# Matmuls on zeros with 32 partitions and 32 columns of the array, in an attention and FFN kernel

## The diff under test

The zero matmuls now multiply a 32x32 corner of the tile of zeros with 32 partitions of it, repeated to 512 columns, and write 32 partitions of PSUM. Their number, their places and their waits are as they were.

```diff
+IDLE_ROWS = 32
...
             def keep_warm(count):
                 pe.wait_ge(s_warm, 1)
                 for _ in range(count):
-                    te.matmul(WARMUP[:], warm[:], warm[:].unsqueeze(1).broadcast_to([P, 4, P]), start=True, stop=True)
+                    te.matmul(WARMUP[0:IDLE_ROWS], warm[0:IDLE_ROWS, 0:IDLE_ROWS], warm[0:IDLE_ROWS, :].unsqueeze(1).broadcast_to([IDLE_ROWS, 4, P]), start=True, stop=True)
...
             def fill(count):
...
-                    te.matmul(WARMUP[:], warm[:], warm[:].unsqueeze(1).broadcast_to([P, 4, P]), start=True, stop=True)
+                    te.matmul(WARMUP[0:IDLE_ROWS], warm[0:IDLE_ROWS, 0:IDLE_ROWS], warm[0:IDLE_ROWS, :].unsqueeze(1).broadcast_to([IDLE_ROWS, 4, P]), start=True, stop=True)
...
             def keep_busy(count):
...
-                    te.matmul(BUSY[:], warm[:], warm[:].unsqueeze(1).broadcast_to([P, 4, P]), start=True, stop=True)
+                    te.matmul(BUSY[0:IDLE_ROWS], warm[0:IDLE_ROWS, 0:IDLE_ROWS], warm[0:IDLE_ROWS, :].unsqueeze(1).broadcast_to([IDLE_ROWS, 4, P]), start=True, stop=True)
...
             def fill_wait(count):
...
-                    te.matmul(BUSY[:], warm[:], warm[:].unsqueeze(1).broadcast_to([P, 4, P]), start=True, stop=True)
+                    te.matmul(BUSY[0:IDLE_ROWS], warm[0:IDLE_ROWS, 0:IDLE_ROWS], warm[0:IDLE_ROWS, :].unsqueeze(1).broadcast_to([IDLE_ROWS, 4, P]), start=True, stop=True)
```

## The computation

```python
x = x + xattn(layernorm(x), ctx, ctx, ...)   # x, ctx: 128 x 64 x 128, float32
x = x + ffn(layernorm(x), w_gate, w_up, w_down)

# xattn (mLSTM, 8 heads of 16; q from x, k and v from ctx)
log_fg = log_sigmoid(qkv @ fgate_kernel + fgate_bias)
cs = cumsum(log_fg)
log_D = where(tril, cs[:, None] - cs[None, :] + igate[None, :], -inf)
m = max(log_D, axis=-1)
C = (q @ (k / 4).T) * exp(log_D - m)
h = (C / (max(abs(sum(C)), exp(-m)) + 1e-6)) @ v
out = layernorm_per_head(h) * weight

# ffn, every operand quantised to FP4 in blocks of 16 and back
h = silu(fp4(x) @ fp4(w_gate).T) * (fp4(x) @ fp4(w_up).T)   # 352 wide
out = fp4(h) @ fp4(w_down).T
```

## The kernel as it stood

| | before |
|---|---|
| time, median of 3 runs | 73.53 us (73.4 to 73.71) |
| the profiled execution's own time | 73.64 us |
| its span, slowest core (core 7) | 71.9 us |
| TensorE matmuls busy | 67.5 us (94%) |
| VectorE busy | 56.5 us (79%) |
| ScalarE busy | 46.2 us (64%) |
| zero matmuls of line 929 (14 of them) | 5.5 us, mean 574 ns |
| zero matmuls of line 1119 (20 of them) | 5.8 us, mean 436 ns |
| chain that ended last, TensorE's share | 80% |

### One profiled run, no edit

One profiled execution on the slowest core, in us unless ns is written; L12 is line 12 of the kernel. 1 busy time (PEld: TensorE's weight loads), 2 busy tenths in 40 slices (PEclk: granted clock), 3 DMA queues, 4 the chain that ended last, 5 costly groups with the idle time before them and its releaser, 6 DMA issues.

```text
span 71.9 us, 1579 instructions; the slowest of 8 cores (64.7 to 71.9 us)
## 1 busy us (share of the span) xinstructions
PE 67.5 (94%) x492; PEld 48.4 (67%) x492; DVE 56.5 (79%) x194; ACT 46.2 (64%) x122; POOL 40.7 (57%) x65
## 2 busy tenths in 40 slices
PE   4997999999999999999999999998999989999960
PEld 1332599798876988878856455654466858979950
DVE  3868999999927846779789995979999989976230
ACT  5122486299968969362979684749586699668600
POOL 7971000550582999999198670076679689981000
PEclk9999999988888888888888888888888888888888
DMA  0799996000000000000000000000000000202021
GB/s 6 255 186 248 285 310 236 11 14 0 0 0 0 0 9 5 0 0 0 0 9 0 0 0 0 0 0 5 5 0 0 0 0 0 73 9 73 0 95 51
DMA packets 1880, 3.38 MB, mean 47 GB/s; under 512 B 208, under 2 KB 1104, under 8 KB 1872
## 3 DMA queue, kind: packets, MB, share of 16 engines
q1 hardware_dynamic: 1872, 3.29, 15.7%
HBM read 2.76 MB, written 0.52 MB: 46 GB/s over the span
## 4 chain that ended last, share of the span: by engine, by line
PE 80%; DMA 6%; ACT 6%; DVE 2%; issue 1%; SPq 1%; ACTq 0%
PE ps L992 12%; PE ps L1109 10%; PE ps L1068 7%; PE ps L1119 7%; PE ps L1031 7%; PE ps L1082 6%; DMA x_all<-x 6%; PE ps L1007 3%; PE ps L967 3%; PE ps L1010 3%; PE ps L1015 3%; PE ps L1099 3%; PE ps L939 3%; PE ps L953 2%; PE ps L946 2%; PE ps L1125 2%
## 5 line engine op out<-in xcount | busy, mean ns | idle before, releaser
L992 PE MATMUL ps<-qbd,kTm 128*128 128x256 f32 x32 | 9.1, 437 | 0.0
L1109 PE MATMUL ps<-wdT,hqT 128*128 128x128 f32 x48 | 7.9, 312 | 0.4 <-ACT hqT L562 0.4
L755 DVE SCALAR_TENSOR_TENSOR C<-ps,D 128x512 f32<-128x512 f32 x8 | 5.4, 690 | 3.4 <-ACT D L488 2.3
L1109 PEld LDWEIGHTS ps<-wdT,hqT 128*128 128x128 f32 x48 | 7.1, 223 | 1.2 <-ACT hqT L562 0.9
L397 POOL TENSOR_TENSOR hg<-hs,hw 128x352 bf16<-128x352 f32 x7 | 6.5, 931 | 2.1 <-DVE hs L865 2.1
L992 PEld LDWEIGHTS ps<-qbd,kTm 128*128 128x128 f32 x32 | 6.9, 223 | 1.1
L488 ACT ACTIVATE D<-ps 128x512 f32<-128x512 f32 x8 | 4.7, 591 | 3.9 <-PE ps L1015 3.9
L1082 PE MATMUL ps<-wT,xqT 128*128 128x352 f32 x16 | 7.2, 541 | 0.0
L1068 PE MATMUL ps<-wT,xqT 128*128 128x352 f32 x16 | 6.9, 542 | 0.2 <-ACT xqT L536 0.2
L383 POOL TENSOR_TENSOR xg<-xs,xw 128x256 bf16<-128x256 f32 x4 | 2.9, 725 | 7.0 <-DVE xs L827 7.0
L929 PE MATMUL ps<-warm 128*128 128x512 bf16 x14 | 5.5, 574 | 1.0 <-DVE warm L620 1.0
(11 more groups left out here) (135 smaller groups left out, 170.5 us busy)
## 6 DMA issues: line engine op xcount, KB each, us to landing
cb<-c SPq DMA_DIRECT2D x1, 840.0 KB, 9.5
wall<-wts SPq DMA_DIRECT2D x1, 576.0 KB, 8.0
x_all<-x SPq DMA_DIRECT2D x2, 256.0 KB, 3.5
ctx_T<-ctxT SPq DMA_DIRECT2D x2, 256.0 KB, 5.0
out<-out_sb SPq DMA_DIRECT2D x3, 128.0 KB, 1.9
pk<-pack SPq DMA_DIRECT2D x1, 128.0 KB, 4.3
cw<-centre SPq DMA_DIRECT2D x1, 128.0 KB, 6.1
out<-out_sb SPq DMA_DIRECT2D x2, 64.0 KB, 1.6
```

What stands on the lines that cost most here:

```text
L992: mm = te.matmul(LG[t][:, b2 * 256:(b2 + 1) * 256], kTm[:, b].rearrange("p h s -> p (h s)"), qbd[:, b].rearrange("p a s -> p (a s)"), star ...
L1109: mm = te.matmul(DN[t], hqT[t % RING][:, c, :], wdT[:, c, :], start=(c == 0), stop=(i >= PE_ADDS and c == 2))
```

## A guess before measuring

TensorE was taken to bound the kernel, busy 67.5 of 71.9 us. Unchanged zero-matmul durations gave 73.53 + 0 us, borders at most 0.3; the forecast was 73.5 us, between 72.6 and 75.6.

## Measured

The edit saved 4.4% of the run time.

The changed kernel takes 70.72 us (70.14 to 71.3, 4 runs) against 73.62 us for the kernel before in the same session; the ratio is 0.956, 95% interval 0.945 to 0.967. It is faster by 2.9 us, outside the predicted range.

A forecast was written before the change was run, and what follows sets the result against it.

The forecast's parts named there:

- As the real matmuls seem to cause the fall, I expect it to stay: Six cores' fall to clock 0.81 at about 14 us, during back-to-back real fp32 matmuls, was expected to remain.
- The route to slower: At the start, small matmuls don't raise the clock from 1.2 GHz: 2.3 us moves into real work, 75.8 us; slower 0.3.
- The gain: Were the fall to 0.81 to go, every core would look like core 0: 73.53 - 6.6 = 66.9 us; faster 0.2.
- Zero matmuls last as long as before: Each zero matmul still streams 512 columns, so its duration stays and real matmuls start at the same times: + 0 us.
- The borders: Switches between small and large array use, some eight, a few tens of ns each, most before a wait: at most 0.3 us.

## Looking back

### Why the prediction was wrong

**The main cause.** The changed kernel is faster (70.72 against 73.62 us) because its cores no longer fall to a granted clock of 0.81 at 13 to 14 us, and they no longer fall because TensorE reaches its full rate late. Behind 14 zero matmuls on 32 partitions it is still at 1.2 GHz; the full rate comes in real work, at 11.7 us on core 0 and near 15 us on core 4, where behind 14 on 128 partitions it came by 7 us. The fall had made the slowest core 71.9 us where one that escaped it took 65.3. Making only the early zero matmuls small gives 70.08 us and clock 1.0 in the traced execution; making only the middle ones small leaves the fall in five of six executions. With equal cells, and small ones in the middle of both, 32 partitions by 128 columns rise late and give 70.79 us, while 128 partitions by 32 columns rise early, fall on all eight profiled cores and give 78.45 us, a part of it lost again at 1.2 GHz in the middle. With 10 of the 14 early ones large, some cores rose early and some late in one and the same kernel. By spans and clocks, neither core was late in the 4 of 16 pairs that fell, and at least one was in each of the other 12.

**"As the real matmuls seem to cause the fall, I expect it to stay" is the step that failed.** Its first half held as far as the runs go: 14 zero matmuls of 128 by 128 in the middle at full clock cause no fall. But I took the rise at the start and the fall some 8 us later as two separate matters, one that could make the kernel slower and one that could make it faster. They are linked: over four kernels with a late rise, 1 of 64 pairs of cores in 16 executions fell; over 14 executions of the kernel before, 35 of 56 did, at least one in each, and one pair is enough to set the time. An early rise does not always bring the fall, as the other 21 pairs show, and how often it does differed between the two sessions of experiments (11 of 28 pairs, then 24 of 28).

**The route to slower came true, and its size was nearly right, in part by luck.** I priced small matmuls that don't raise the clock at 2.3 us. Core 0, at full clock in both traces, went from 65.3 to 67.8 us: 2.5 us. Of these, 1.83 stand at the start of the middle block, and the late rise can have cost no more than that; the rest comes at the borders of the small blocks there. The 2.3 was what the low level had cost the filler, and says nothing of how long the real work would run at it: until 11.7 us on core 0, near 15 us on core 4. The Trainium skill (TensorE: Matmul & The Clock Gate, Part 1) has the clock set by how busy the array has been. The runs agree only in part: 14 small matmuls ran without a gap for 6.15 us and TensorE stayed at 1.2 GHz, while behind 14 on 128 partitions with 32 columns it was at the upper level by 7 us.

**The gain had the right size too, but stood alone.** Without the fall I had 73.53 - 6.6 = 66.9 us. With the 2.5 us that core 0 lost that is 69.4, and the slowest of eight cores adds 1.6 more: core 4, with the latest rise, has a span of 69.4 us where core 0 has 67.8. That makes 71.0 us, and the profiled execution took 71.3.

**Zero matmuls last as long as before: right at an equal clock.** A middle block of 14 takes 3.19 us in both shapes. The borders, up to 0.3 us in the sum, were undersized: each first pair of real matmuls behind a small block takes 0.86 us and not 0.76, and over the three small blocks of the middle core 0 falls back by 2.50 - 1.83 = 0.67 us. The kernel with only the early ones small is about 0.6 us faster than the change (70.08 and 70.72, measured in two sessions), and 0.7 us faster than the one with 32 partitions by 128 columns early and small ones in the middle (70.79, in the same session).

**On the limit itself.** The Trainium skill (TensorE: Matmul & The Clock Gate, Part 1) has a limit of 13/16 take a whole die once a third core runs dense matmuls, and says that operands of all zeros do not trip it. The level agrees (0.81), and so does the part on zeros: 14 of 128 by 128 in the middle, 3.20 us long, kept a clock of 1.0. The reach differs, and here the measurement decides: it took pairs, cores 0 and 1, 2 and 3, and so on, in one execution of the kernel before only cores 2 and 3 (72.4 us at 0.849 and 0.848) with the six others at 1.0.

**What stays open.** Why a late rise spares a pair: because less full-rate float32 work stands in front of the time at which the others fall, or because it then overlaps less with the loads, which end by about 13 us. No run parts these. The mere amount of full-rate work is not the reason, as core 7 after runs at 1.00 from about 13 us to its end at 68.4 without a fall. Nor is the late rise a guarantee: in one execution of the kernel with only the early ones small, cores 2 and 3 fell all the same, and it took 75.59 us.

### What to carry to other kernels

Filler matmuls are worth a test without them: here leaving out all early ones gave 68.92 us, against 73.97 with them in the same session (the change took 70.72 in another), since the early full clock that they bought was taken back for the rest of the kernel. A filler of 32 partitions did not hold the clock here: with large ones early and small ones in the middle, some cores lost it there, and the real matmuls behind them took nearly twice as long (1.54 us for 0.86). When eight cores run, compare the spans and clocks of all of them, and ask of any change in a clock early in the kernel what it does to the clock later.

### What the runs showed that I had not expected

- With equal cells in use, the clock was up by 7 us behind zero matmuls on 128 partitions and 32 columns, and not before 11 us behind those on 32 partitions and 128 columns. Sizes between 32 and 128 partitions were not run.
- The fall to 0.81 took neighbouring cores together; in 14 executions of the kernel before no core of a pair fell alone.
- PEclk, the granted clock by stretches, reads 1.00 in the first stretch at 1.2 GHz, but shows a later return to that level (0.59 in 7 to 8.5 us, 0.57 in 39 to 42 us).
